# Cross-attention and grouped experts: transposes in tiles of 64 rows, and two score subtractions back to back

## The diff under test

Four kinds of transposes (the first half of the probabilities, queries, keys, reciprocals) are made as two tiles of 64 rows each, with a 64 x 64 part of the identity, and the two tiles write into different banks. For this `B0` and `U1` become one tensor `BU` of two banks, and queries, keys and reciprocals go to pairs of banks of `A`. The evacuations on ScalarE read both banks with strides. TensorE makes the first probabilities behind the scores, and reciprocals and then queries and keys behind the values. VectorE makes both score subtractions back to back, ahead of the first gated product. Some waits move or are added with the banks.

```diff
@@ -129,8 +129,11 @@
 
 
         A = stack.enter_context(nc.psum_tensor("A", [P, NG, 512], F32))
-        B = [bank("B0"), bank("B1")]
-        U = [bank("U0"), bank("U1")]
+
+        BU = stack.enter_context(nc.psum_tensor("BU", [P, 2, 512], F32))
+        B = [BU[:, 0, :], bank("B1")]
+        U = [bank("U0"), BU[:, 1, :]]
+        FB = {(i, g): BU[:, i, g * S:(g + 1) * S] for i in range(2) for g in range(NG)}
 
 
         x_first = sem("x_first")
@@ -329,18 +332,23 @@
 
         @block.tensor
         def _(pe):
-            def q_both(p):
-
-                pe.wait_ge(xn1_ready, p + 1)
-                for hp in range(2):
-                    mm = pe.transpose(A[:, 1, hp * P:(hp + 1) * P], xn1[:, hp, :, :].rearrange("p g c -> p (g c)"),
-                                      ident[:, :])
-                mm.then_inc(q_t, 1)
-
-            def k_both(p):
-                pe.wait_ge(cs_ready, p + 1)
-                pe.transpose(A[:, 1, 2 * P:3 * P], CS[:, :, :, :].rearrange("p g a d -> p (g a d)"),
-                             ident[:, :]).then_inc(k_t, 1)
+            def row_tiles(out_of, src_of, n):
+
+                for j in range(n):
+                    for i in range(2):
+                        rows = slice(S * i, S * i + S)
+                        m = pe.transpose(out_of(i, j), src_of(rows, j), ident[rows, rows])
+                return m
+
+            def queries_t():
+                row_tiles(lambda i, j: A[:, 1 + 2 * i, j * S:(j + 1) * S],
+                          lambda rows, j: xn1[rows, j, :, :].rearrange("p g c -> p (g c)"), 2).then_inc(q_t, 1)
+                row_tiles(lambda i, j: A[:, 1 + 2 * i, 2 * S:3 * S],
+                          lambda rows, j: CS[rows, :, :, :].rearrange("p g a d -> p (g a d)"), 1).then_inc(k_t, 1)
+
+            def recs_t():
+                row_tiles(lambda i, j: A[:, 2 * i, D + j * S:D + (j + 1) * S],
+                          lambda rows, j: RB[rows, j, :, :].rearrange("p h d -> p (h d)"), 2).then_inc(r_t, 1)
 
             def score_tiles(p):
 
@@ -353,16 +361,30 @@
                             m = pe.matmul(o, QT[rows, hp, b, :], KT[rows, :, b, :], start=True, stop=True)
                 m.then_inc(scores, 1)
 
-            def probs_t(p, b):
-                pe.wait_ge(probs, 2 * p + b + 1)
-                if b == 1:
-                    pe.wait_ge(pt_ready, 2 * p + 1)
-                elif not isinstance(p, int) or p >= 4:
+            def wait_first_probs(p):
+                pe.wait_ge(probs, 2 * p + 1)
+                if not isinstance(p, int) or p >= 4:
                     pe.wait_ge(a_lo, 2 * p - 6)
                 elif p > 0:
                     pe.wait_ge(pt_ready, 2 * p)
+                if not isinstance(p, int) or p > 2:
+                    pe.wait_ge(au_ready, 4 * p - 8)
+                else:
+                    pe.wait_ge(prep_lo, NU if p else NGU)
+
+            def first_probs_t(p):
+
                 for g in range(NG):
-                    m = pe.transpose(B[0][:, g * P:(g + 1) * P], PR[:, b, g * P:(g + 1) * P], ident[:, :])
+                    for i in range(2):
+                        rows = slice(S * i, S * i + S)
+                        m = pe.transpose(FB[i, g], PR[rows, 0, g * P:(g + 1) * P], ident[rows, rows])
+                m.then_inc(p_t, 1)
+
+            def second_probs_t(p):
+                pe.wait_ge(probs, 2 * p + 2)
+                pe.wait_ge(pt_ready, 2 * p + 1)
+                for g in range(NG):
+                    m = pe.transpose(BU[:, 0, g * P:(g + 1) * P], PR[:, 1, g * P:(g + 1) * P], ident[:, :])
                 m.then_inc(p_t, 1)
 
             def values(p):
@@ -382,6 +404,8 @@
                         pe.wait_ge(prep_lo, NU)
                 if not isinstance(q, int) or q > 0 or j >= 2:
                     pe.wait_ge(au_ready, 4 * q + j - 1)
+                if j == 1 and (not isinstance(q, int) or q < PAIRS - 2):
+                    pe.wait_ge(pt_ready, 2 * q + 5)
                 o = U[j % 2][:, 0:WID[j]]
                 cols = slice(OFF[j], OFF[j] + WID[j])
                 for k in range(KC):
@@ -434,13 +458,14 @@
                                                   GU_raw[:, j * GP + gl, half_, k * P:(k + 1) * P], ident[0:I, 0:I])
                     else:
                         pe.wait_ge(dn_in, 16 * G)
+                        pe.wait_ge(pt_ready, 1)
                         for c in range(KC):
                             mm = pe.transpose(tb[:, c * P:(c + 1) * P], DN_raw[:, c, which * P:(which + 1) * P], ident[:, :])
                     mm.then_inc(prep_t, 1)
 
             def step(ld, ln, nxt, s, v, m, u, d, prep):
                 if v is not None:
-                    probs_t(v, 0)
+                    wait_first_probs(v)
                 if s is not None:
                     pe.wait_ge(kt_ready, s + 1)
                     if not isinstance(s, int) or s > 0:
@@ -448,6 +473,8 @@
                     if not isinstance(s, int) or s >= 5:
                         pe.wait_ge(final, s - 4)
                     score_tiles(s)
+                if v is not None:
+                    first_probs_t(v)
                 prepare(prep[0])
                 if u is not None:
                     up_piece(u, 0)
@@ -456,7 +483,7 @@
                         pe.wait_ge(x1_ready, m + 1)
                     inner_t(d, 0)
                 if v is not None:
-                    probs_t(v, 1)
+                    second_probs_t(v)
                 if u is not None:
                     up_piece(u, 1)
                 if d is not None:
@@ -464,24 +491,23 @@
                         pe.wait_ge(pt_ready, 2 * v + 2)
                     inner_t(d, 1)
                 if s is not None:
-                    pe.wait_ge(sub_ready, 2 * s + 1)
-                if v is not None:
-                    values(v)
-                prepare(prep[1])
+                    pe.wait_ge(sub_ready, 2 * s + 2)
                 if nxt is not None:
-                    q_both(nxt)
-                    k_both(nxt)
+                    pe.wait_ge(xn1_ready, nxt + 1)
+                    pe.wait_ge(cs_ready, nxt + 1)
                 if v is not None:
                     pe.wait_ge(rb_ready, v + 1)
-                    for hp in range(2):
-                        mm = pe.transpose(A[:, 0, D + hp * P:D + (hp + 1) * P], RB[:, hp, :, :].rearrange("p h d -> p (h d)"), ident[:, :])
-                    mm.then_inc(r_t, 1)
+                    values(v)
+                    recs_t()
+                if nxt is not None:
+                    queries_t()
+                prepare(prep[1])
                 if u is not None:
                     up_piece(u, 2)
                     up_piece(u, 3)
                 if d is not None:
-                    if s is not None:
-                        pe.wait_ge(sub_ready, 2 * s + 2)
+                    if v is not None:
+                        pe.wait_ge(rt_ready, v + 1)
                     down_half(d, 0)
                     down_half(d, 1)
                 if m is not None:
@@ -507,8 +533,9 @@
                 prepare(prep[2])
 
             pe.wait_ge(ident_ready, 1)
-            q_both(0)
-            k_both(0)
+            pe.wait_ge(xn1_ready, 1)
+            pe.wait_ge(cs_ready, 1)
+            queries_t()
             schedule(pe, step)
 
 
@@ -525,13 +552,13 @@
 
             def q_evac(p):
                 act.wait_ge(k_t, p + 1)
-                act.activation(QT[:, :, :, :].rearrange("p hp b t -> p (hp b t)"), A[:, 1, 0:D], ACT.Copy).then_inc(qt_ready, 1)
+                act.activation(QT[:, :, :, :].rearrange("p hp b t -> p b hp t"),
+                               A[:, 1:4:2, 0:2 * S].rearrange("p b (hp t) -> p b hp t", hp=2), ACT.Copy).then_inc(qt_ready, 1)
 
             def k_evac(p):
 
                 for a in range(2):
-                    m = act.activation(KT[:, a, :, :].rearrange("p b k -> p (b k)"), A[:, 1, D:D + P], ACT.Copy,
-                                       scale=own[:, a:a + 1])
+                    m = act.activation(KT[:, a, :, :], A[:, 1:4:2, 2 * S:3 * S], ACT.Copy, scale=own[:, a:a + 1])
                 m.then_inc(kt_ready, 1)
 
             def exps(p, b):
@@ -540,8 +567,12 @@
 
             def p_evac(p, b):
                 act.wait_ge(p_t, 2 * p + b + 1)
-                act.activation(PT[:, b, :, :, :, :].rearrange("p gg hp b t -> p (gg hp b t)"), B[0][:, :],
-                               ACT.Copy).then_inc(pt_ready, 1)
+                if b == 0:
+                    act.activation(PT[:, b, :, :, :, :].rearrange("p gg hp b t -> p b (gg hp) t"),
+                                   BU[:, :, 0:D].rearrange("p b (g t) -> p b g t", t=S), ACT.Copy).then_inc(pt_ready, 1)
+                else:
+                    act.activation(PT[:, b, :, :, :, :].rearrange("p gg hp b t -> p (gg hp b t)"), BU[:, 0, :],
+                                   ACT.Copy).then_inc(pt_ready, 1)
 
             def tanh(q, j):
                 act.wait_ge(up_done, 4 * q + j + 1)
```

(12 more changed lines are left out.)

## The computation

```python
# attention: 16 heads of 16 dims, 4 key groups, 64 queries x 64 keys in each of 64 batches
scores = einsum('bghsd,bgtd->bghst', heads(layernorm(x)), heads(ctx)) * 16 ** -0.5
x = x + einsum('bghst,bgtd->bghsd', softmax(scores), heads(ctx)) @ Wc.T + bc
# experts: router over 32, top 8, merged into 8 groups with one dominant expert each
h = layernorm(x); p = softmax(h @ gate_weight.T)
top_val, top_idx = top_k(p, 8); top_val /= sum(top_val)
w = einsum('tk,tkg->tg', top_val, one_hot(merge_groups[top_idx], 8))
gate, up = split(einsum('th,goh->tgo', h, gate_up_proj[dominant]), 2)
x = x + einsum('tg,tgh->th', w, einsum('tgi,ghi->tgh', silu(gate) * up, down_proj[dominant]))
```

## Where the time went without the edit

| | |
|---|---|
| median of 3 runs | 400.97 us (399.67 to 402.11) |
| profiled execution | 401.46 us, span 399.7 us |
| PE busy | 376.0 us (94%) |
| PEld (weight loads) busy | 336.9 us (84%) |
| DVE busy | 344.8 us (86%) |
| ACT busy | 219.9 us (55%) |
| POOL busy | 227.4 us (57%) |
| chain that ended last | PE 87%, DVE 5% |

### Profiler output for the unedited kernel

The page is one execution under the profiler, slowest core; times in us unless marked ns, Lnnn a source line. Parts: engine busy times, 40 slices in busy tenths (PEclk is TensorE's granted clock), DMA queues, the critical chain, the costliest instruction groups (busy, mean ns, idle before and its releaser), DMA issues.

```text
span 399.7 us, 12550 instructions
## 1 busy us (share of the span) xinstructions
PE 376.0 (94%) x3730; PEld 336.9 (84%) x3730; DVE 344.8 (86%) x1138; ACT 219.9 (55%) x658; POOL 227.4 (57%) x339
## 2 busy tenths in 40 slices
PE   1777989999999999999999999999999999999995
PEld 1555878889989988889989988889988999999984
DVE  2887899999999999999999999999999999896751
ACT  2554566555565666555556666555556566655430
POOL 2513266666555566666555566666555566555552
PEclk9997999999999999999999999999999999999998
DMA  7712101111111111111111111111111111001000
GB/s 182 172 41 41 24 10 35 33 36 36 36 20 23 36 36 33 33 36 36 36 23 27 29 36 34 34 34 36 36 32 24 23 21 22 19 18 21 14 13 29
DMA packets 54869, 14.59 MB, mean 37 GB/s; under 512 B 44962, under 2 KB 54850, under 8 KB 54850
## 3 DMA queue, kind: packets, MB, share of 16 engines
q1 hardware_dynamic: 52130, 13.65, 15.8%
q10 hardware_dynamic: 2720, 0.71, 0.8%
HBM read 10.14 MB, written 4.19 MB: 36 GB/s over the span
## 4 chain that ended last, share of the span: by engine, by line
PE 87%; DVE 5%; issue 2%; SPq 2%; POOL 1%; DMA 1%; ACT 1%; POOLq 0%; DVEq 0%
PE U L388 12%; PE U L390 11%; PE U L389 11%; PE B L504 7%; PE B L365 7%; PE A L406 6%; PE A L405 6%; PE A L404 6%; PE B L397 5%; PE A L353 5%; PE A L374 4%; PE A L336 2%; PE A L477 2%; PE U L494 2%; DMA GU_raw<-in_L_ffn_gate_up_proj 1%
## 5 line engine op out<-in xcount | busy, mean ns | idle before, releaser
L388 PE MATMUL U<-WU_hi,X_hi 128*128 128x384 f32 (+1 forms) x256 | 96.3, 376 | 1.1 <-DVE X_lo L771 0.9
L389 PE MATMUL U<-WU_lo,X_hi 128*128 128x384 f32 (+1 forms) x256 | 87.4, 342 | 0.0
L390 PE MATMUL U<-WU_hi,X_lo 128*128 128x384 f32 (+1 forms) x256 | 87.4, 341 | 0.0
L830 POOL TENSOR_TENSOR GW<-GT,WG 128x384 f32<-128x384 f32 x64 | 52.9, 827 | 52.6 <-DVE WG L763 52.6
L550 ACT ACTIVATE GT<-U 128x192 f32<-128x192 f32 x128 | 42.8, 335 | 65.1 <-PE U L390 63.7
L796 POOL TENSOR_TENSOR rs<-ag,half 128x1 f32<-128x1 f32 x64 | 35.1, 549 | 62.8 <-DVE ag L618 62.8
L834 POOL TENSOR_TENSOR AW<-AU,GW 128x384 f32<-128x384 f32 x64 | 64.3, 1004 | 6.2
L543 ACT ACTIVATE PT<-B 128x512 f32<-128x512 f32 x64 | 38.9, 608 | 31.6 <-PE B L365 31.6
L406 PE MATMUL A<-DN_hi,AT_lo 128*128 128x256 f32 x192 | 54.4, 283 | 0.0
L404 PE MATMUL A<-DN_hi,AT_hi 128*128 128x256 f32 x192 | 54.4, 283 | 0.0
L405 PE MATMUL A<-DN_lo,AT_hi 128*128 128x256 f32 x192 | 54.3, 283 | 0.0
(11 more groups left out here) (81 smaller groups left out, 850.4 us busy)
## 6 DMA issues: line engine op xcount, KB each, us to landing
out<-X SPq DMA_DIRECT2D x32, 128.0 KB, 1.7
X<-in_x SPq DMA_DIRECT2D x28, 128.0 KB, 2.1
VB<-in_ctx SPq DMA_DIRECT2D x128, 16.0 KB, 2.1
GU_raw<-in_L_ffn_gate_up_proj SPq DMA_DIRECT2D x8, 192.0 KB, 4.6
CTX<-in_ctx SPq DMA_DIRECT2D x28, 32.0 KB, 1.8
DN_raw<-in_L_ffn_down_proj SPq DMA_DIRECT2D x8, 96.0 KB, 2.9
X<-in_x ACTq DMA_DIRECT2D x1, 256.0 KB, 2.9
WC_raw<-in_L_xattn_Wc ACTq DMA_DIRECT2D x4, 64.0 KB, 4.4
```

Source lines behind the costliest of these rows:

```text
L388: pe.matmul(o, X2_hi[:, k, :], WU_hi[:, k, cols], start=(k == 0), stop=False)
L389: pe.matmul(o, X2_hi[:, k, :], WU_lo[:, k, cols], start=False, stop=False)
L390: m = pe.matmul(o, X2_lo[:, k, :], WU_hi[:, k, cols], start=False, stop=(k == KC - 1))
L830: pool.tensor_tensor(GW[:, cols].rearrange("p (g i) -> p g i", i=I), GT[:, cols].rearrange("p (g i) -> p g i", i=I), WG[:, n * h:(n + 1) * ...
```

## Measured

Slower: a run takes 1.3% more time than it did.

The changed kernel takes 406.5 us (median of 4 runs, 406.06 to 408.34) against 401.54 us for the kernel before in the same comparison: a ratio of 1.013, 95% interval 1.011 to 1.0154. It is slower by 5 us, where 393 us was forecast.

The account below looks back on a forecast made before the run. TensorE was taken to bound the kernel, with VectorE close behind. A likely pair of 10.9 us instead of 11.21 saves 0.3 us times some 28 pairs, 8 us: 401 - 8 = 393 us, range 386 to 401.5.

Parts of the forecast that it names:

- TensorE bounds the kernel: Steady stretch: TensorE busy for all of 100 us, one pair of batches taking 11.21 us.
- VectorE has little slack: Steady stretch: VectorE busy 93.0 of 100 us, about 0.8 us free per pair, its floor near 10.7 us.
- the two half tiles of a couple share the array: Nine transposes per pair: a couple takes 0.055 to 0.08 us against 0.11 whole, saving TensorE 0.3 to 0.5 us.
- two more changes of tile size cost 0.1 us together: TensorE, each steady pair: two added tile-size changes estimated at 0.1 us together, leaving 0.2 to 0.45 us saved.
- The feared limit: Steady pair: VectorE's second subtraction, moved 0.34 us ahead, ends about 211.9, TensorE reaching the values near 212.1; fits barely.
- The way to a slower kernel that was named: Nine transposes: row tiles don't overlap, adding 0.9 us per pair, about 425 us; chance of slower overall 0.12.

## Review

### Why the prediction was wrong

The kernel became 5 us slower (406.5 against 401.5 us), and the prediction had it 8 us faster. The main cause is TensorE's new list in the first steps, while the pipeline fills and the weights are still being prepared. The fourth output projection started 7.15 us later there (68.27 against 61.12 us). With the old list put back for these steps alone (whole first probabilities in pairs 0 and 1 with it), and everything else as changed, the kernel took 401.0 us (400.6 for the kernel before beside it); the kernel before with only the new list for these steps took 407.6 us (401.2 beside it).

1. That TensorE bounds the kernel, at 11.21 us for a pair, and VectorE has little slack: right. After the change TensorE is busy for all of the 100 us from 100 to 200, and the pair takes 11.17 us.

2. The prediction summed only the steady pairs and put the filling at nothing, without a reason. This is the step that turned the sign. Three things add up there. The half tiles write into a bank (`BU[:, 1]`, once `U1`) that weight preparation also uses, so TensorE waits at the head of the step until the prepared weights are evacuated (copied out of PSUM); that wait alone, added to the kernel before, took it from 401.2 to 403.6 us. The first probabilities now come behind the scores, so the second ones, which share their bank, wait 0.78 us for an evacuation on ScalarE (0.16 us before), and from scores to values one step takes 4.54 us where it took 3.18, some of it at the lower clock. And the preparing transposes come behind the queries, while ScalarE's list has their evacuation ahead of the reciprocals'. So VectorE waits, `ON` (the values times the reciprocals, which the output projection reads) comes later, and from the first values to the first output projection it takes 32.64 - 27.54 = 5.1 us where it took 29.35 - 25.55 = 3.8. With only the first probabilities of the first two pairs put back the kernel took 403.1 us, with the preparing transposes and the values' waits back as well 401.0.

VectorE in the kernel after, at the place where it waits for the late preparing transposes:

```profile
30.42 0.42 DVE L711 TENSOR_TENSOR DN_lo<-U,DN_hi 128x256 fp32r<-128x256 f32 x1 [2.40 <-ACT DN_hi L594]
...
32.21 0.38 DVE L781 TENSOR_TENSOR ON<-A,RT 128x256 f32<-128x256 f32 x1
```

3. That the two half tiles of a couple share the array, at 0.055 to 0.08 us where a whole transpose costs 0.11: right as a rate, as far as modelled ends can tell. The eight tiles of the first probabilities span 0.46 us with 0.235 us for one alone, so (0.46 - 0.235) / 7 = 0.032 us a tile, 0.064 a couple. By this estimate four couples stream in 0.26 us instead of 0.44.

4. That two more changes of tile size cost 0.1 us together: mis-sized, and this is why the steady part gained 1 us and not 8. (The sum had a slip as well: a saving of 0.3 to 0.5 us less 0.1 leaves at most 0.4, not 0.45.) The kernel with the new order and whole tiles needs 1.63 us from the start of the first probabilities to the transposes behind the up product, and the one with half tiles needs 1.63 us too. So the 0.18 us that four couples save in streaming, by the estimate above, are given back in full around the extra change from 64-row tiles to whole ones. Behind the values the same trade leaves 0.05 us of 0.23 that five couples would save. Together the two changes took some 0.36 us, again an estimate, and not 0.1. Between the two kernels only the tiles, their banks and their evacuations differ, and their pairs take 11.18 and 11.17 us. The Trainium skill, TensorEngine Tiling (Array Packing), section Tiling Modes, says that changing the tiling mode, other than going from tile to tile, drains the engine. The trace agrees in so far as the stretch with one change more was no shorter (1.63 us with either); a drain by itself is not seen in it.

5. The order itself moved little: the pair went from 11.21 to 11.18 us with whole tiles in the new order. Before, the output projection was followed by whole transposes 0.86 us after its start; now it is followed by the small score tiles after 0.96 us, and taking four of the six waits out of that gap left it at 0.96. The 0.53 us from whole first probabilities to scores became 0.42 us from whole first probabilities to the up product. The change of tile size didn't vanish when its neighbours were swapped, it moved.

6. One cost had not been counted at all: more waits stand ahead of the values. They are fulfilled, but the gap between the start of the transposes and the values grew from 0.47 to 0.54 us. With three of them moved up it was 0.47 again and the pair 11.11 us; that more than doubles the steady gain of 0.04 us a pair. The kernel took 405.7 us, which is not clear of the changed one's 406.5, and it is small beside the filling.

7. The feared limit, VectorE's second subtraction ahead of the values, did not bind. It ended at 206.09 + 1.28 = 207.37 us, and the values began at 207.94.

8. The way to a slower kernel that was named, row tiles that don't overlap, at 425 us, was not what happened: a couple took 0.064 us, not 0.2. The time came out slower by another way, the filling.

Per steady pair, TensorE's starts add up as follows (us):

| stretch | before | changed | new order, whole tiles | changed, fewer waits |
|---|---|---|---|---|
| projection to next transposes behind the first up product | 3.25 | 3.21 | 3.21 | 3.22 |
| last transposes ahead of the values | 0.47 | 0.54 | 0.52 | 0.47 |
| behind the values to the second up piece | 1.67 | 1.61 | 1.66 | 1.63 |
| whole pair | 11.21 | 11.17 | 11.18 | 11.11 |

### What to carry to other kernels

When a change moves work to other PSUM banks or swaps two entries of an engine's list, follow the new waits through the filling of the pipeline too. A wait that is long fulfilled in the steady part can be the longest one while weights are still being prepared, and 32 pairs of 0.04 us don't pay for 7 us once. Small tiles are worth their change of tile size only when enough of them stand in a row: here 0.18 us of saved streaming (an estimate) was just what one more change cost. When a list must change for the steady part, the first steps can keep the old one, as they are written out anyway; here that gave back the whole loss (401.0 us), though it brought no gain over the kernel before (400.6 us beside it).

### What the runs showed of the hardware

Three fulfilled waits in TensorE's list cost 0.07 us ahead of the values, and four ahead of the scores, behind the slower float32 projection, cost nothing that shows.

With half tiles in the place of whole ones, and the order the same, the 0.18 us of streaming saved by four couples were gone by the next transposes (1.63 us with either), and the pair stayed at 11.17 to 11.18 us.

TensorE's clock in the filling reads oddly. The column behind the five engines is the granted clock. In the kernel before it is low from 34 to 42 us:

```profile
34.00:37.00 3.00, 2.47 (x23) 1.73 (x23) 2.79 (x8) 2.12 (x6) 1.69 (x3) 0.64 0.06 8
37.00:42.00 5.00, 4.13 (x41) 3.06 (x42) 2.69 (x8) 1.15 (x4) 0.84 (x2) 0.53 0.25 46
```

and in the kernel after:

```profile
37.00:42.00 5.00, 3.34 (x60) 2.29 (x44) 3.95 (x11) 2.23 (x4) 1.51 (x3) 1.00 0.01 3
42.00:48.00 6.00, 4.82 (x58) 2.94 (x52) 3.13 (x9) 1.45 (x5) 1.13 (x3) 1.00 0.24 41
```

The column says 1.00 for the kernel after, yet the same output projection took 2.08 us at 32.64 and 2.07 at 44.80, and 1.03 us at 202.34; the scores took 1.16 us four times up to 46.80, and 0.69 to 0.70 later. For the projection that is the ratio of the two levels, 1.2 and 2.4 GHz. Before, the scores at 31.28 took 0.69 us and those at 40.73 1.11. So some of the loss in the filling is the lower clock; TensorE was busy for 29.25 of the first 49.8 us, where it was busy for 33.08 before. This share was not measured by itself. The lower clock alone does not make the loss: with the old list put back in the first steps the third and fourth scores took 1.16 us too, and the kernel took 401.0 us. The Trainium skill, TensorE: Matmul & The Clock Gate, Part 1, warns that the trace's clock events are not always reliable. The durations here agree with that warning.

The lower clock also comes and goes at the very end, where TensorE works in short bursts between waits. Matmuls of the last down product stood 0.21 us apart in the kernel before and in the changed one with fewer waits, and 0.12 us apart in the changed one, which made some 1 us of the span. Two kernels that differ by less than that can't be ranked by one span of each.
